# The output of a recurrence from one sigmoid instead of two exponentials

## The diff under test

Dividing the output by Bc, with s = sigmoid(o - u - k) = A / (A + Bc), gives out = (s (p - v) + v) / (1 + s (q - 1)). The clamped exponents and their two exponentials go; a sigmoid comes, and ScalarE's Exp shrinks from four quarters of `eb` to two. The instruction that releases `wkv_B` is now the Sigmoid, which ScalarE issues at the end of its slot, behind the Ln and Exp of the tile before.

```diff
-        eb = [sb1(f"eb{i}", [P, 4, TT]) for i in range(2)]
+        eb = [sb1(f"eb{i}", [P, 3, TT]) for i in range(2)]
...
                 if i < NCT:
                     b = i % 2
                     e.wait_ge(dv.sem, dv.val(("A", t, i)))
-                    e.activation(ap2(eb[b], 0, 4 * TT), ap2(eb[b], 0, 4 * TT), ACT.Exp
-                                 ).then_inc(ac.tick(("ex", t, i)), 1)
+                    e.activation(ap2(eb[b], 0, 2 * TT), ap2(eb[b], 0, 2 * TT), ACT.Exp
+                                 ).then_inc(ac.tick(), 1)
                 if 1 <= i <= NCT:
                     b = (i - 1) % 2
                     e.wait_ge(dv.sem, dv.val(("B", t, i - 1)))
-                    e.activation(dn[b][:], dn[b][:], ACT.Ln).then_inc(ac.tick(), 1)
+                    e.activation(dn[b][:], dn[b][:], ACT.Ln, bias=ones[:, 0:1]).then_inc(ac.tick(), 1)
                     own()
                     e.activation(dn[b][:], dn[b][:], ACT.Exp, scale=-1.0
                                  ).then_inc(ac.tick(("rec", t, i - 1)), 1)
+                if i < NCT:
+
+                    b = i % 2
+                    e.activation(ap2(eb[b], 2 * TT, TT), ap2(eb[b], 2 * TT, TT), ACT.Sigmoid
+                                 ).then_inc(ac.tick(("ex", t, i)), 1)
...
                 o_prev, o_cur = ap2(ob, 0, TT), ap2(ob, 1, TT)
+                own()
                 e.tensor_copy(ob[:, 0:1], stO[:, ct:ct + 1]).then_inc(dv.tick(), 1)
...
+                e.tensor_copy(stO[:, ct:ct + 1], ob[:, TT:TT + 1]).then_inc(dv.tick(), 1)
+                e.tensor_tensor(ap2(eb[b], TT, TT), k_ct, o_cur, ALU.subtract).then_inc(dv.tick(), 1)
+                yield
                 e.scalar_tensor_tensor(ap2(eb[b], 2 * TT, TT), o_prev, prm[:, NCT + ct:NCT + ct + 1],
-                                       k_ct, ALU.subtract, ALU.subtract).then_inc(dv.tick(), 1)
-                yield
-                e.tensor_tensor(ap2(eb[b], TT, TT), k_ct, o_cur, ALU.subtract).then_inc(dv.tick(), 1)
-                e.tensor_copy(stO[:, ct:ct + 1], ob[:, TT:TT + 1]).then_inc(dv.tick(), 1)
-                own()
-                e.tensor_scalar(ap2(eb[b], 3 * TT, TT), ap2(eb[b], 2 * TT, TT), -1.0, 0.0,
-                                ALU.mult, ALU.min).then_inc(dv.tick(), 1)
-                e.tensor_scalar(ap2(eb[b], 2 * TT, TT), ap2(eb[b], 2 * TT, TT), 0.0, None,
-                                ALU.min).then_inc(dv.tick(("A", t, ct)), 1)
+                                       k_ct, ALU.subtract, ALU.subtract).then_inc(dv.tick(("A", t, ct)), 1)
                 yield
...
                 yield
-                e.tensor_tensor(dn[b][:], e2, ap2(qb, 0, TT), ALU.mult).then_inc(dv.tick(), 1)
-                own()
-                e.tensor_tensor(nm[b][:], e2, ap2(pb, 0, TT), ALU.mult).then_inc(dv.tick(), 1)
-                yield
-                e.tensor_tensor(dn[b][:], dn[b][:], e3, ALU.add).then_inc(dv.tick(("B", t, ct)), 1)
-                e.tensor_tensor(bv[:], e3, v_ct, ALU.mult).then_inc(dv.tick(), 1)
+                e.scalar_tensor_tensor(dn[b][:], ap2(qb, 0, TT), -1.0, sg, ALU.add, ALU.mult
+                                       ).then_inc(dv.tick(("B", t, ct)), 1)
                 e.tensor_copy(stQ[:, ct:ct + 1], qb[:, TT:TT + 1]).then_inc(dv.tick(), 1)
-                yield
-                own()
-                e.tensor_tensor(nm[b][:], nm[b][:], bv[:], ALU.add).then_inc(dv.tick(), 1)
+                own()
+                e.tensor_tensor(nm[b][:], ap2(pb, 0, TT), v_ct, ALU.subtract).then_inc(dv.tick(), 1)
                 e.tensor_copy(stP[:, ct:ct + 1], pb[:, TT:TT + 1]).then_inc(dv.tick(), 1)
+                yield
+                own()
+                e.tensor_tensor(nm[b][:], nm[b][:], sg, ALU.mult).then_inc(dv.tick(), 1)
+                yield
+                own()
+                e.tensor_tensor(nm[b][:], nm[b][:], v_ct, ALU.add).then_inc(dv.tick(), 1)
                 yield
```

More of the change, by code:

```diff
@@ L650, in wkv_B @@
                 v_ct = ap2(v_sb, ct * TT, TT)
-                e0, e1, e2, e3 = [ap2(eb[b], i * TT, TT) for i in range(4)]
+                e0, e1, sg = [ap2(eb[b], i * TT, TT) for i in range(3)]
                 e.wait_ge(ac.sem, ac.val(("ex", t, ct)))
@@ L662, in wkv_B @@
                 yield
-                e.tensor_tensor(dn[b][:], e2, ap2(qb, 0, TT), ALU.mult).then_inc(dv.tick(), 1)
+                e.scalar_tensor_tensor(dn[b][:], ap2(qb, 0, TT), -1.0, sg, ALU.add, ALU.mult
+                                       ).then_inc(dv.tick(("B", t, ct)), 1)
+                e.tensor_copy(stQ[:, ct:ct + 1], qb[:, TT:TT + 1]).then_inc(dv.tick(), 1)
                 own()
-                e.tensor_tensor(nm[b][:], e2, ap2(pb, 0, TT), ALU.mult).then_inc(dv.tick(), 1)
-                yield
-                e.tensor_tensor(dn[b][:], dn[b][:], e3, ALU.add).then_inc(dv.tick(("B", t, ct)), 1)
-                e.tensor_tensor(bv[:], e3, v_ct, ALU.mult).then_inc(dv.tick(), 1)
-                e.tensor_copy(stQ[:, ct:ct + 1], qb[:, TT:TT + 1]).then_inc(dv.tick(), 1)
+                e.tensor_tensor(nm[b][:], ap2(pb, 0, TT), v_ct, ALU.subtract).then_inc(dv.tick(), 1)
+                e.tensor_copy(stP[:, ct:ct + 1], pb[:, TT:TT + 1]).then_inc(dv.tick(), 1)
                 yield
                 own()
-                e.tensor_tensor(nm[b][:], nm[b][:], bv[:], ALU.add).then_inc(dv.tick(), 1)
-                e.tensor_copy(stP[:, ct:ct + 1], pb[:, TT:TT + 1]).then_inc(dv.tick(), 1)
+                e.tensor_tensor(nm[b][:], nm[b][:], sg, ALU.mult).then_inc(dv.tick(), 1)
+                yield
+                own()
+                e.tensor_tensor(nm[b][:], nm[b][:], v_ct, ALU.add).then_inc(dv.tick(), 1)
                 yield
```

## The program it belongs to

```python
def step(carry, kv_t):
    p, q, o = carry
    k_t, v_t = kv_t
    uk = u + k_t
    no = jnp.maximum(o, uk)
    A = jnp.exp(o - no)
    Bc = jnp.exp(uk - no)
    out = (A * p + Bc * v_t) / (A * q + Bc)
    wo = w_exp + o
    no2 = jnp.maximum(wo, k_t)
    A2 = jnp.exp(wo - no2)
    B2 = jnp.exp(k_t - no2)
    return ((A2 * p + B2 * v_t, A2 * q + B2, no2), out)
...
rwkv = sr * wkv(w, u, k, v)
return jnp.einsum('btc,dc->btd', rwkv, Wo)
```

## Where the time went without the edit

| | |
|---|---|
| time, median of 3 (lowest, highest) | 3653.46 us (3652.61, 3655.09) |
| the profiled execution: time, span of its slowest core | 3652.02 us, 3650.4 us |
| TensorE, VectorE, ScalarE busy | 3139.6, 2443.6, 927.7 us (86%, 67%, 25%) |
| share of the chain that ended last | PE 74%, DVE 14%, DMA 4%, issue 4%, ACT 1% |
| granted TensorE clock, the 8 cores | 0.971 to 0.974 |

### Profiler output for the unedited kernel

The page is one execution under the profiler, slowest core; times in us unless marked ns, Lnnn a source line. Parts: engine busy times, 40 slices in busy tenths (PEclk is TensorE's granted clock), DMA queues, the critical chain, the costliest instruction groups (busy, mean ns, idle before and its releaser), DMA issues.

```text
span 3650.4 us, 41863 instructions; the slowest of 8 cores (3640.3 to 3650.4 us)
## 1 busy us (share of the span) xinstructions
PE 3139.6 (86%) x14294; PEld 1410.0 (39%) x14342; DVE 2443.6 (67%) x3719; ACT 927.7 (25%) x1048; POOL 101.6 (3%) x165
## 2 busy tenths in 40 slices
PE   0007868699999999999999999999999999999198
PEld 0003333244444444444444444444444444444043
DVE  3774348856795678747885679567884788565733
ACT  3551014302240233112330224013321223022120
POOL 0002100000000000000000000000000000000000
PEclk9999989899999999999999999999999999999599
DMA  8858953364537473556446453746355644645123
GB/s 256 277 180 252 260 137 94 78 190 123 174 121 187 128 195 120 139 161 181 131 120 191 130 172 121 185 124 195 126 136 164 179 133 120 189 103 174 56 84 78
DMA packets 479152, 562.71 MB, mean 154 GB/s; under 512 B 376032, under 2 KB 376032, under 8 KB 473824
## 3 DMA queue, kind: packets, MB, share of 16 engines
q1 hardware_dynamic: 478944, 560.02, 54.0%
HBM read 398.48 MB, written 69.21 MB: 128 GB/s over the span
## 4 chain that ended last, share of the span: by engine, by line
PE 74%; DVE 14%; DMA 4%; issue 4%; ACT 1%; SPq 1%; DVEq 0%; another core or an unknown queue 0%; POOL 0%; ACTq 0%; POOLq 0%
PE psA L858 39%; PE psA L874 24%; PE psA L907 8%; DMA wch<-Wffn 3%; PE psA L924 3%; DVE hbuf L745 2%; ACT wch L415 1%; DVE qf L519 1%; DVE hbuf L732 1%; DVE hm L751 1%; DVE red L493 1%; DVE qb L656 1%; DVE pb L660 1%; DVE hm L757 1%; DVE nm L680 1%
## 5 line engine op out<-in xcount | busy, mean ns | idle before, releaser
L858 PE MATMUL psA<-ring,xqT 128*128 128x512 fp8e4 x8192 | 1783.8, 380 | 127.5 <-DMA ring<-scr_f 71.9
L858 PEld LDWEIGHTS psA<-ring,xqT 128*128 128x128 f16 x8192 | 802.2, 98 | 1107.1 <-issue 153.4
L874 PE MATMUL psA<-ring,hqT 128*128 128x512 fp8e4 x4096 | 890.5, 380 | 13.7 <-DMA hqT<-hbuf 11.5
L445 ACT ACTIVATE gate<-psA,gsc 128x512 f32<-128x512 f32 x512 | 347.2, 687 | 1679.8 <-PE psA L858 1546.8
L745 DVE SCALAR_TENSOR_TENSOR hbuf<-psA,usc,gate 128x512 f16<-128x512 f32 x512 | 380.6, 746 | 386.2 <-PE psA L858 350.6
L874 PEld LDWEIGHTS psA<-ring,hqT 128*128 128x128 f16 x4096 | 401.3, 98 | 500.6 <-issue 20.4
L907 PE MATMUL psA<-lrp,ring 128*128 128x512 bf16 x1504 | 332.0, 381 | 29.2 <-DVE lrp L593 27.6
L772 DVE SCALAR_TENSOR_TENSOR xs<-psA,dsc,xs 128x1024 f32<-128x1024 f32 x64 | 80.2, 1281 | 349.7 <-DMA xs<-x 191.1
L751 DVE TENSOR_REDUCE hm<-hbuf 128x1 f32<-128x1024 f16 x192 | 234.2, 1220 | 21.2 <-DVE hbuf L745 1.8
L907 PEld LDWEIGHTS psA<-lrp,ring 128*128 128x128 bf16 x1536 | 150.7, 98 | 210.6 <-issue 30.8
L924 PE MATMUL psA<-ring,lrp 128*128 128x512 bf16 x496 | 135.5, 435 | 107.5 <-DVE lrp L682 63.9
(11 more groups left out here) (82 smaller groups left out, 1927.2 us busy)
## 6 DMA issues: line engine op xcount, KB each, us to landing
ring<-scr_f SPq DMA_DIRECT2D x384, 512.0 KB, 5.7
ring<-scr_a SPq DMA_DIRECT2D x128, 512.0 KB, 4.6
wch<-Wffn SPq DMA_DIRECT2D x24, 2048.0 KB, 14.9
xs<-x SPq DMA_DIRECT2D x15, 2048.0 KB, 11.2
scr_x<-xs SPq DMA_DIRECT2D x15, 2048.0 KB, 10.1
xs<-scr_x SPq DMA_DIRECT2D x15, 2048.0 KB, 11.2
atf<-Watt SPq DMA_DIRECT2D x16, 1024.0 KB, 10.2
out<-xs SPq DMA_DIRECT2D x8, 2048.0 KB, 9.1
```

The lines of the kernel that those rows point to most:

```text
L445: e.activation(gate[n % 4][:], psum(2 * (n % 4), IW), ACT.Silu, scale=gsc[f][:, sub:sub + 1]).then_inc(ac.tick(("gate", f, t, n)), 1)
L858: mm = e.matmul(psum(b + j, IW), ap2(xqT, ct * TT + sub * P, P), bass.AP(ring8[s], ct * IW, [[UB, P], [1, IW]]), start=(ct == 0), stop=(ct ...
L874: mm = e.matmul(psum(2 * sub + cw, 512), ap2(hqT, (k * NJ + j) * TT + sub * P, P), bass.AP(ring8[s], j * C + cw * 512, [[UB, P], [1, 512]] ...
```

## Measured

The edit saved 1.0% of the run time.

The changed kernel takes 3616.16 us (median; 3614.52 to 3618.79) against 3652.61 us before (3652.31 to 3655.09): 36.5 us less, a ratio of 0.990 with a 95% interval of 0.9886 to 0.9914. The profiled execution took 3614.52 us, with a span of 3613.0 us. VectorE's busy time fell from 2443.6 to 2369.1 us, ScalarE's rose from 927.7 to 1035.1 us.

The account below looks back on a forecast made before the run. TensorE was taken to bound most of the span, VectorE only round 1's gate and up and the end. Savings of 10.8 and 5.9 us, with ScalarE hidden, gave -16.7 us: 3637 us, range 3630 to 3646.

Parts of the forecast that it names:

- two places: Round 1's gate and up, and the slots after the last tile: only there does VectorE's work set the end.
- rounds 2 to 7 are set by TensorE and a tail of evacuations after the slots, so I count nothing there: Rounds 2 to 7, gate and up with the evacuations behind the slots: no saving counted from less VectorE work.
- Round 1: Gate and up of round 1: 8 tiles with about 1.35 us less VectorE work each, -10.8 us.
- The end: Slots alone after the last tile: four exponent steps of 0.85 us and five output steps of 0.5 us, -5.9 us.
- ScalarE's added loads: ScalarE's 1.28 us load before the Sigmoid and loads back to Exp: hidden behind about 4 us of other VectorE work.
- strongest rival: Longer ScalarE slot delays the next gate, about 1.1 us in some 32 slots, about 35 us: 3672 us; slower 0.06.

## Looking back

### Why the prediction was wrong

- **Main cause of the outcome: less VectorE work per slot, and it counted in rounds 1 to 7 and at the end, not in two places.** The kernel became 36.5 us faster, where 16.7 were forecast. With VectorE's work put back alone, in the new order and with the Sigmoid, the kernel took 3655 to 3658 us against 3647 us of the kernel before on the same chip; with the two clamps alone left out of the kernel before, about 28 us went.
- **The step that failed: "rounds 2 to 7 are set by TensorE and a tail of evacuations after the slots, so I count nothing there".** They gave 24.7 of 37.0 us. Gate and up did stay at 110.51 us in each of them. But the output projection behind it needs all eight banks, and the last of these come free only when VectorE evacuates the last four of the 32 output tiles of gate and up. The first of the four, tile 28, was evacuated 102.9 to 103.3 us after the stage's start, because VectorE was still working off the slots. TensorE has it ready at 100.3 us: with Exp in the Sigmoid's place VectorE stands idle before it for 1.0 to 1.4 us and begins at 100.3 us in every round. The 2.6 to 3.0 us between these went from each round, 16.4 us in all. Another 0.7 to 2.7 us per round, 8.4 us in all, went behind the idle time: TensorE stopped once instead of twice, and was granted 1.2 GHz for less of the stretch that followed, or not at all. The stretch that the prediction read as the matmuls of gate and up, 119.9 us with VectorE busy for 108.6 of them, was 110.5 us of gate and up and then the first matmuls of the projection with two stops, of 2.51 and 3.23 us, both waiting for VectorE.
- **The same step, half right: there is a tail that no saving in the slots removes.** With the clamps alone left out, about 60% of the work, the projections fell by 3.2 to 3.7 us, nearly as far as with the whole change. Once VectorE meets TensorE at tile 28, the four evacuations with a quantization between them, 5.1 us each, set the rest: the projection still takes 17.4 to 19.4 us.
- **Round 1, forecast -10.8 us by 8 tiles of 1.35 us, measured -6.8.** The place was right, the saving per tile was 1.07 us, 8.6 us in all. The durations in the trace overlap: slots that run alone follow each other by 12.78 us before and 11.71 us after, and there a product of 0.69 us costs 0.60 us, or 0.79 us where the next waits for it. The changed code has more such waits: for one at the start of a slot, and because sum and product of the numerator now follow each other. Another 1.3 us probably went to the Sigmoid's table load, by medians of eight cores that differ by some 3 us: with Exp in its place the stage took 142.1 us against 143.4, and VectorE's wait of 0.97 us for the gate behind the first Sigmoid was gone. The clamps alone saved 6.7 us here, as much as the whole change and more than their 8 x 0.67 us; this stays open.
- **The end, forecast -5.9 us, measured -4.7.** The place and the mechanism were right, with the same error of size: four exponent steps of 0.67 us (the clamps alone left out saved 2.7 us) and five output steps of 0.40 us, where 0.85 and 0.5 were taken.
- **ScalarE's added loads are hidden: right in the time, not in the reason.** There are 136 loads of 1.28 us in the slots, against 46 before, and 107 us more busy time. The prediction held that VectorE has enough other work to cover them; its strongest rival was a wait of about 1.1 us in some 32 slots. The wait came, 1.1 to 1.5 us for the gate behind one Sigmoid in each of rounds 2 to 7. It cost 0.3 us at most only because VectorE, so delayed, still comes to tile 28 just as TensorE has it ready (at 100.3 us, in two of the rounds at 100.7). That the two meet there is luck: with a little more work in the slots the wait would add to the time. The kernel with the work put back seems to show this: it has a wait of 0.7 to 1.0 us there and took 9 us more than the kernel before, of which 0.19 us per slot is work that was put back in excess.

### What to carry to other kernels

An engine that is busy for 90% of a stage and hands its work to the next stage is not hidden because the stage's own matmuls run through: look at what the next stage waits for first, and when the last hand-overs begin against the earliest time that the matmuls allow. That difference is what less work can bring there directly; here the clock behind the stops gave half as much again. A wait that costs no time may only be covered by another wait: look where the engine meets the next limit. Price an elementwise instruction by the distance from start to start in a place where it runs in a row, not by its duration, and count each wait on the instruction just before it.

### What the runs showed of the hardware

- Neighbouring 128x512 f32 VectorE products start 0.60 us apart at a duration of 0.69 us, and 0.79 us apart when the second waits for the first. The Trainium skill, "VectorE: DVE Perf Modes", section "The DRAIN you can't avoid", reports a test with eight copies in which a semaphore after each cost nothing extra; these rows differ, and the measurement decides.
- After a stop of TensorE the granted clock made two outcomes of one and the same stage. Behind a stop of 3.76 us in round 2, 51 recorded matmuls took 13.07 us on one core and 52 took 11.38 us on another; behind one of 3.40 us, 51 took 11.38 us in one round and 12.75 us in another of the same core. In the 4.6 us behind the stop the granted clock was 0.63 and 0.70 of full speed in the slower ones and 1.00 in the faster. What decides between them is not shown.
